# Listing the rows of expert blocks: one-hot products in PSUM instead of a scattered table in DRAM

## The edit

Each slot number is split into its row within a block and its block. For each 128 tokens, VectorE makes a one-hot matrix of the row (`row_hot`, 128 x 128) and one of the block multiplied by id and by weight (`blk_val`, 128 x 94); TensorE multiplies the two and sums all 32 products in one PSUM bank, in four groups of eight. The id is summed as its difference from the pad row's id, and `pad_f` is added when it is read. The table in DRAM, its 32 indirect stores and its read back are gone. `list_blocks` stands later in VectorE's order. The `b1` table moves from `mem` to the space of `acc`; its first half is loaded when the first eight base tiles are stored, its second half when the last eight are, and the load of `b2`'s first half stands ahead of that.

```diff
--- before.py
+++ after.py
-        B1_AT = B2_AT + E * D
-        LATE_AT = B1_AT + E * 2 * F
+        LATE_AT = B2_AT + E * D + E * 2 * F
...
-        b1_all = view(mem, B1_AT, E, 2 * F)
+        b1_all = view(acc_again, 0, E, 2 * F)
...
+        row_hot = view(r0, 8192, 2, GROUP, P)
+        blk_val = sb("blk_val", [P, 2, GROUP, 2 * NBLK])
...
-            sp.wait_ge(s["ids_stored"], 16 * TOPK * NT)
-            sp.dma_start(pair_r[:].rearrange("j p o -> j (p o)"),
-                         pair_dram.rearrange("(j p) o -> j (p o)", p=P)).then_inc(s["ids_loaded"], 16)
-
+            sp.wait_ge(s["early_stored"], 16 * NT // 2)
+            sp.dma_start(b1_all[:, 0:E // 2], r_b1[0:E // 2].unsqueeze(0).to_broadcast([P, E // 2, 2 * F])).then_inc(s["loaded_b1"], 16)
             sp.wait_ge(s["sh_ready"], SH * FC * B)
-            sp.dma_start(b1_all[:, 0:E // 2], r_b1[0:E // 2].unsqueeze(0).to_broadcast([P, E // 2, 2 * F])).then_inc(s["loaded_b1"], 16)
             for j in range(SLOTS):
                 load_down(j, j)
             sp.wait_ge(s["so_ready"], NT)
+            sp.dma_start(b2_all[:, 0:E // 2], r_b2[0:E // 2].unsqueeze(0).to_broadcast([P, E // 2, D])).then_inc(s["loaded_b2"], 16)
+            sp.wait_ge(s["late_stored"], 16 * NT // 2)
             sp.dma_start(b1_all[:, E // 2:E], r_b1[E // 2:E].unsqueeze(0).to_broadcast([P, E // 2, 2 * F])).then_inc(s["loaded_b1"], 16)
-            sp.dma_start(b2_all[:, 0:E // 2], r_b2[0:E // 2].unsqueeze(0).to_broadcast([P, E // 2, D])).then_inc(s["loaded_b2"], 16)
...
-            pool.wait_ge(s["slots_ready"], 1)
-            pool.wait_ge(s["pair_made"], 1)
-            pool.wait_ge(s["weights_ready"], TOPK)
-            pool.wait_ge(s["id_zero"], 16)
-            for k in range(TOPK):
-                for t in range(NT):
-                    pool.indirect_dma_start(out=pair_dram, out_offset=bass.IndirectOffsetOnAxis(slot[:, k, t:t + 1], 0),
-                                            in_=pair[:, k, t, :], in_offset=None).then_inc(s["ids_stored"], 16)
-
             def store_base(t):
                 pool.wait_ge(s["so_added"], t + 1)
-                pool.dma_start(out[t * P:(t + 1) * P, :], acc[:, t]).then_inc(s["base_stored"], 16)
+                pool.dma_start(out[t * P:(t + 1) * P, :], acc[:, t]).then_inc(s["early_stored" if t < NT // 2 else "late_stored"], 16)
...
                 dve.tensor_copy(slot[:], slot_f[:]).then_inc(s["slots_ready"], 1)
+                dve.wait_ge(s["slots_ready"], 1)
+                dve.tensor_scalar(slot[:], slot[:], P - 1, None, ALU.bitwise_and).then_inc(s["slots_ready"], 1)
+                dve.wait_ge(s["slots_ready"], 2)
+                dve.tensor_copy(slot_row[:], slot[:]).then_inc(s["slotrow_made"], 1)
+                dve.wait_ge(s["slotrow_made"], 1)
+                dve.tensor_tensor(slot_blk[:], slot_f[:], slot_row[:], ALU.subtract).then_inc(s["slotrow_made"], 1)
+                dve.tensor_tensor(slot_id[:], early_f[:].unsqueeze(1).to_broadcast([P, TOPK, NT]), slot_row[:],
+                                  ALU.subtract).then_inc(s["slotrow_made"], 1)
+                dve.wait_ge(s["slotrow_made"], 2)
+                dve.tensor_scalar(slot_blk[:], slot_blk[:], 1.0 / P, None, ALU.mult).then_inc(s["slotrow_made"], 1)
+
+            def spread_pairs(g):
+
+                k, tiles = g // 2, slice(g % 2 * GROUP, (g % 2 + 1) * GROUP)
+                dve.wait_ge(s["slotrow_made"], 4)
+                dve.wait_ge(s["weights_ready"], TOPK)
+                since(dve, s["group_listed"], g - 1)
+                dve.tensor_tensor(row_hot[:, g % 2], row_f[:].unsqueeze(1).to_broadcast([P, GROUP, P]),
+                                  slot_row[:, k, tiles].unsqueeze(2).to_broadcast([P, GROUP, P]),
+                                  ALU.is_equal).then_inc(s["rowhot_made"], 1)
+                since(dve, s["blkval_made"], 2 * g)
+                dve.tensor_tensor(blk_hot, iota_f[:, 0:NBLK].unsqueeze(1).to_broadcast([P, GROUP, NBLK]),
+                                  slot_blk[:, k, tiles].unsqueeze(2).to_broadcast([P, GROUP, NBLK]),
+                                  ALU.is_equal).then_inc(s["blkhot_made"], 1)
+                dve.wait_ge(s["blkhot_made"], g + 1)
+                for o, value in enumerate((slot_id, weight)):
+                    dve.tensor_tensor(blk_val[:, g % 2, :, o * NBLK:(o + 1) * NBLK], blk_hot,
+                                      value[:, k, tiles].unsqueeze(2).to_broadcast([P, GROUP, NBLK]),
+                                      ALU.mult).then_inc(s["blkval_made"], 1)
+
+            def list_ids():
+
+                dve.wait_ge(s["ids_listed"], 1)
+                dve.tensor_scalar(ids[:], ps[:, SIDE_BANK[0], 0:NBLK], pad_f[:, 0:1], None, ALU.add).then_inc(s["ids_ready"], 1)
+                dve.tensor_copy(row_w[:], ps[:, SIDE_BANK[0], NBLK:2 * NBLK]).then_inc(s["ids_ready"], 1)
...
             hidden_shared(9)
-            list_blocks()
+            spread_pairs(0)
             hidden_rests(8)
             hidden_rests(9)
+            spread_pairs(1)
             hidden_shared(10)
             hidden_rests(10)
+            spread_pairs(2)
             hidden_shared(11)
             hidden_rests(11)
-            add_shared(2, every)
+            spread_pairs(3)
+            list_blocks()
+            add_shared(2, range(2))
+            list_ids()
+            add_shared(2, range(2, LT))
             for i in range(12, 16):
                 hidden_shared(i)
                 hidden_rests(i)
-            dve.wait_ge(s["idst_ready"], 1)
-            dve.tensor_copy(ids[:], ps[:, SIDE_BANK[0], 0:NBLK]).then_inc(s["ids_ready"], 1)
-            dve.tensor_copy(row_w[:], ps[:, SIDE_BANK[0], NBLK:2 * NBLK]).then_inc(s["ids_ready"], 1)
...
+            def list_pairs(g):
+
+                pe.wait_ge(s["rowhot_made"], g + 1)
+                pe.wait_ge(s["blkval_made"], 2 * (g + 1))
+                if g == 0:
+                    pe.wait_ge(s["cnt_made"], 1)
+                for i in range(GROUP):
+                    mm = pe.matmul(ps[:, SIDE_BANK[0], 0:2 * NBLK], row_hot[:, g % 2, i], blk_val[:, g % 2, i],
+                                   start=(g == 0 and i == 0), stop=(g == 2 * TOPK - 1 and i == GROUP - 1))
+                mm.then_inc(s["ids_listed" if g == 2 * TOPK - 1 else "group_listed"], 1)
...
             up_shared(10)
+            list_pairs(0)
             up_shared(11)
+            list_pairs(1)
             up_shared(12)
+            list_pairs(2)
+            list_pairs(3)
             down_shared(2)
             up_shared(13)
             up_shared(14)
             up_shared(15)
-            pe.wait_ge(s["place_made"], 1)
-            pe.wait_ge(s["ids_loaded"], 16)
-            for o in range(2):
-                mm = pe.transpose(ps[:, SIDE_BANK[0], o * NBLK:(o + 1) * NBLK], pair_r[:, :, o], ident[0:NBLK, 0:NBLK])
-            mm.then_inc(s["idst_ready"], 1)
             down_shared(3)
```

More of the change, by code:

```diff
@@ L43 @@
 CROWS = 8
+GROUP = NT // 2
 XD = DR + 2 * DS
@@ L52, in bass_xattn_scan_moe_kernel @@
     xn_dram = nc.dram_tensor("xn_scratch", [T + P, D], F32, kind="Internal").ap()
-    pair_dram = nc.dram_tensor("pair_of_slot", [NBLK * P, 2], F32, kind="Internal").ap()
     cm_dram = nc.dram_tensor("cm_rows", [B, DS, L], F32, kind="Internal").ap()
@@ L200, in bass_xattn_scan_moe_kernel @@
         wsum = sb("wsum", [P, NT])
-        pair = sb("pair", [P, TOPK, NT, 2])
-        pad_i = sb("pad_i", [NBLK, P], I32)
-        iota_i = sb("iota_i", [P, 48], I32)
+        row_i = sb("row_i", [P, P], I32)
+        row_f = sb("row_f", [P, P])
         iota_f = sb("iota_f", [P, 48])
@@ L206, in bass_xattn_scan_moe_kernel @@
         tok_f = sb("tok_f", [P, NT])
+        pad_f = sb("pad_f", [P, 1])
+        early_f = sb("early_f", [P, NT])
+        weight = sb("weight", [P, TOPK, NT])
+        slot_row = sb("slot_row", [P, TOPK, NT])
+        slot_blk = sb("slot_blk", [P, TOPK, NT])
+        slot_id = sb("slot_id", [P, TOPK, NT])
+        row_hot = view(r0, 8192, 2, GROUP, P)
+        blk_val = sb("blk_val", [P, 2, GROUP, 2 * NBLK])
         half_i = sb("half_i", [P, 2 * ((NBLK + 3) // 2)], I32)
@@ L223, in bass_xattn_scan_moe_kernel @@
         slot_f = sb("slot_f", [P, TOPK, NT])
-        slot = sb("slot", [P, TOPK, NT], U32)
+        slot = sb("slot", [P, TOPK, NT], I32)
         blk_cmp = sb("blk_cmp", [P, NBLK, E])
+        blk_hot = blk_cmp[:].rearrange("p j e -> p (j e)")[:, 0:GROUP * NBLK].rearrange("p (g j) -> p g j", j=NBLK)
         blk_f = sb("blk_f", [P, NBLK])
@@ L231, in bass_xattn_scan_moe_kernel @@
         blk_slot = sb("blk_slot", [P, NBLK], I32)
-        pair_r = sb("pair_r", [NBLK, P, 2])
         ids = sb("ids", [P, NBLK], U32)
@@ L236, in bass_xattn_scan_moe_kernel @@
         names = """
-        waits_passed loaded_first loaded_scan loaded_b1 loaded_b2 loaded_shared loaded_sdown id_zero
+        waits_passed loaded_first loaded_scan loaded_b1 loaded_b2 loaded_shared loaded_sdown
```

(52 more changed lines are left out.)

## The program it belongs to

```python
aff = sigmoid(einsum('bsd,de->bse', x, wa))
topk_p, topk_i = top_k(aff, 2)
topk_p = topk_p / sum(topk_p, axis=-1, keepdims=True)
combine = sum(one_hot(topk_i, 16) * topk_p[..., None], axis=2)
routed = einsum('bsed,bse->bsd', experts_all(x, rg, rgb, rw1, rb1, rw2, rb2), combine)
shared = sum(experts_all(x, sg, sgb, sw1, sb1, sw2, sb2), axis=2)
return x + shared + routed
# one expert: (gelu(x @ g + gb) * (x @ w1 + b1)) @ w2 + b2
```

## The kernel as it stood

| what | value |
|---|---|
| median of 3 runs | 1017.57 us (1014.06 to 1025.63) |
| the profiled execution, its time and its span | 1011.75 us and 1010.0 us |
| busy: PE, DVE, POOL, ACT | 810.1, 655.4, 611.7, 502.6 us |
| mean granted clock of TensorE | 0.924 |
| routed loop, from 720 us to the end | about 290 us |

### Its profile

How to read it: one execution, slowest core, us unless ns; L and a number is a source line. 1 busy time by engine, 2 the same in 40 slices (tenths; PEclk the granted TensorE clock), 3 DMA queues, 4 the chain that set the end, 5 groups by cost and what they waited for, 6 DMA issues and landing times.

```text
span 1010.0 us, 14383 instructions
## 1 busy us (share of the span) xinstructions
PE 810.1 (80%) x3968; PEld 551.1 (55%) x3969; DVE 655.4 (65%) x675; ACT 502.6 (50%) x813; POOL 611.7 (61%) x519
## 2 busy tenths in 40 slices
PE   5998167777777777777448898898899999999991
PEld 2432166666666676666436676786445444454440
DVE  2768989999998999899778766722123323333330
ACT  2667179887886788688322342201233333333330
POOL 2225649998998899899645444376244443544431
PEclk9986579999998899899859999999999999999996
DMA  5010021121111132120132011067867777886533
GB/s 156 1 46 2 0 86 61 43 57 46 45 53 53 42 109 66 41 59 1 43 125 84 1 43 42 1 168 275 320 163 192 179 216 188 210 227 166 92 42 42
DMA packets 33523, 95.50 MB, mean 95 GB/s; under 512 B 6129, under 2 KB 6304, under 8 KB 30144
## 3 DMA queue, kind: packets, MB, share of 16 engines
q1 hardware_dynamic: 20448, 65.42, 19.4%
q0 software_dynamic: 13024, 29.45, 14.4%
HBM read 122.16 MB, written 21.45 MB: 142 GB/s over the span
## 4 chain that ended last, share of the span: by engine, by line
PE 36%; DVE 7%; POOL 6%; issue 4%; DMA 4%; ACT 1%; DVEq 0%; POOLq 0%; ACTq 0%
PE ps L1494 15%; PE ps L1511 7%; DVE r L939 3%; POOL pair_of_slot L532 3%; PE ps L1361 2%; PE ps L1362 2%; PE ps L1363 2%; PE ps L1485 2%; DMA out<-sg,ids 2%; PE ps L1318 2%; PE ps L1305 1%; DVE r L993 1%; DMA mem<-in_r_b 1%; PE ps L1353 1%; PE ps L1502 1%
## 5 line engine op out<-in xcount | busy, mean ns | idle before, releaser
L473 POOL TENSOR_TENSOR r<-r,mem 128x512 f32<-128x512 f32 x224 | 293.0, 1338 | 6.8 <-DVE r L939 6.6
L939 DVE TENSOR_TENSOR_SCAN r<-r,ps 128x1024 f32<-128x1024 f32 x128 | 285.7, 2271 | 12.3 <-PE ps L1318 4.9
L1305 PE MATMUL ps<-ident,mem 128*128 128x128 f32 x1024 | 141.8, 284 | 73.9 <-DVE r L939 63.2
L681 ACT ACTIVATE r<-mem,nega 128x511 f32<-128x511 f32 x256 | 169.6, 712 | 40.6 <-DVE r L939 38.8
L1494 PE MATMUL ps<-r,mem 128*128 x376 | 170.9, 598 | 0.5 <-ACT mem L796 0.4
L1305 PEld LDWEIGHTS ps<-ident,mem 128*128 128x128 f32 x1024 | 115.5, 145 | 99.2 <-issue 95.8
L573 POOL DMA_INDIRECT out<-sg,ids x47 | 74.2, 1579 | 145.5 <-DMA out<-sg,ids 96.8
L1318 PE MATMUL ps<-ident,r 128*128 128x128 f32 x1024 | 145.7, 283 | 16.5 <-DVE acc L956 10.6
L1318 PEld LDWEIGHTS ps<-ident,r 128*128 128x128 f32 x1024 | 120.6, 145 | 24.9 <-issue 10.5
L689 ACT ACTIVATE mem<-mem,bc 128x512 f32<-128x512 f32 x192 | 123.7, 707 | 18.6 <-PE ps L1305 18.6
L1494 PEld LDWEIGHTS ps<-r,mem 128*128 128x128 f32 x376 | 71.8, 192 | 90.5 <-issue 90.5
(11 more groups left out here) (167 smaller groups left out, 1073.8 us busy)
## 6 DMA issues: line engine op xcount, KB each, us to landing
r<-in_r_up SPq DMA_DIRECT2D x47, 1024.0 KB
mem<-in_r_down SPq DMA_DIRECT2D x47, 512.0 KB
mem<-cm_rows SPq DMA_DIRECT2D x64, 256.0 KB, 3.2
mem<-in_r_b SPq DMA_DIRECT2D x4, 2048.0 KB, 12.6
r<-in_x SPq DMA_DIRECT2D x4, 1024.0 KB, 4.9
xn_scratch<-r SPq DMA_DIRECT2D x16, 256.0 KB, 2.2
out<-acc POOLq DMA_DIRECT2D x16, 256.0 KB, 4.5
mem<-in_ctx_t SPq DMA_DIRECT2D x4, 512.0 KB, 8.3
```

Of the source, the lines that this page charges most:

```text
L473: pool.tensor_tensor(state[:, k % 2, ec], state[:, k % 2, ec], cb[:, k % CROWS], ALU.mult).then_inc(s["weighed_p"], 1)
L681: act.activation(decay[:, k % 2, ec, 1:L], delta[:, ec, b * L + 1:(b + 1) * L], ACT.Exp, scale=nega[:, ec, n:n + 1]).then_inc(s["decay_rea ...
L939: dve.tensor_tensor_scan(state[:, half, ec:ec + 2].rearrange("p e l -> p (e l)"), decay[:, half, ec:ec + 2].rearrange("p e l -> p (e l)"), ...
L1305: mm = pe.transpose(ps[:, ec, lt * P:(lt + 1) * P], dbu_t[:, k % 2, lt, ec * P:(ec + 1) * P], ident[:])
```

## On the chip

Slower: a run takes 1.9% more time than it did.

| | before | after |
|---|---|---|
| median, 10 runs each | 1018.31 us | 1036.61 us |
| the profiled execution, its span | 1010.0 us | 1028.2 us |
| first counting product on TensorE (start) | 638.7 us | 639.3 us |
| shared work ends, the next bias load is issued | 709.3 us | 721.3 us |
| first bias add of the routed loop | 720.3 us | 739.1 us |

The ratio of after to before is 1.0194, with a 95% interval of 1.0146 to 1.0242. It compares undisturbed runs alone, so it isn't the quotient of the medians.

A forecast was written before the change was run, and what follows sets the result against it. TensorE was taken to set the pace in the shared work, with the bias load as next limit before the routed loop. Shared work 5 us later plus bias 3 us made 8 us longer: 1025 us, range 1014 to 1035.

The forecast's parts named there:

- no change beyond 1%: Whole kernel: time within 1% of before, chance 0.54; slower by over 1% had 0.37, faster by over 1% 0.09.
- the two places where it said the time would be lost: Shared work on TensorE, ending about 5 us later, and the b1 load waiting for the base rows' store, 3 us more.
- the overlap on VectorE: Shared stage: VectorE's one-hot work, some 10 us, fits into its idle time.
- a small wait: Shared stage: TensorE waits briefly for the last one-hot tile; no size of its own, counted in the 5 us.
- what the removed wait gives back: TensorE's wait for the id table's read back, 3.7 us, goes away; about 2 us of it are real gain.
- the bias load behind the store: Before the routed loop: store 5 to 6 us, then b1 load 6 to 7; 12 to 13 for 10, 3 more.
- The products: TensorE's gapless shared stretch: 32 float products, two passes each, 64 passes at 0.11 us cost 7 us.
- about 5 us later: End of the shared work: its delay from added products and a small wait, together with the removed id table wait.
- The early ids: Start of the routed loop: earlier ids gain nothing, since the loop waits for the bias and not for them.
- 5 + 3: Forecast sum: shared work ends 5 us later, bias path takes 3 us more, so 8 us longer.

## Review

### Why the prediction was wrong

The prediction said 1025 us, in a range of 1014 to 1035, and named as its likeliest case no change beyond 1%. It was 1036.6 us against 1018.3, 1.9% slower. The direction was right, and the two places where it said the time would be lost were right. Wrong was the overlap on VectorE: its one-hot work was said to fit into its idle time and to leave TensorE "a small wait", and it cost 6.5 us. Two more terms were mis-sized: what the removed wait gives back, and the bias load behind the store.

**The main cause.** The kernel got slower because three costs stand on the path ahead of the routed loop: the one-hot products on TensorE (7.1 us), a wait of TensorE for VectorE's last one-hot tiles with the low clock behind it (6.5 us), and the wait of the `b1` load for the base rows' store (6.7 us). The removed id table gave only 3.6 us back. TensorE's stretch from the counting products to the end of the shared work grew by 11.5 us, from 70.6 to 82.1. The wait from there to the first bias add grew by 6.7 us, from 11.1 to 17.8. Together these are the 18.2 us by which the spans differ. With `b1` at its old place again, the second part fell to 9.9 us and the kernel took 1029.3 us. With TensorE's wait in the products also removed, and VectorE's list of blocks out of the way of its adds, the first part fell to 75.5 us and the kernel took 1021.4 us, where the kernel before took 1014.3 us when measured beside it: still 1.0061 of it (1.0022 to 1.0099).

**The products: right.** The prediction took 64 passes at 0.11 us, 7 us, from a row of four short passes. A group of 16 passes at the full clock took 1.76 us, four of them 7.0, and in a kernel without the wait for the one-hot tiles, making every product twice lengthened the stage by 7.05 us. The Trainium skill, "FP8 and Floating Point Precision", section "TensorE Precision Notes", has true FP32 as four passes through the array. The trace counts two instructions for each float product; whether each of them runs two of those passes, no row here shows.

**The wait for the last one-hot tile: mis-sized, and the largest miss.** The prediction had "a small wait" in a shared stage that ends "about 5 us later", and said of VectorE's 10 us that they fit into its idle time. In sum they do, but not in order: the last group's tiles stand behind the remainder of a hidden tile, for which VectorE first waits 3.28 us for ScalarE, and TensorE has nothing ahead of that group in its own order. VectorE's rows of the kernel after:

```profile
...
672.14 0.69 DVE L1003 TENSOR_TENSOR split<-mem,split 128x512 fp32r<-128x512 f32 x1 [3.28 <-ACT split L723]
672.75 1.22 DVE L1091 TENSOR_TENSOR r<-row_f,slot_row 128x1024 f32<-128x1024 f32 x1
...
```

The tiles could have been made in those 3.28 us, as the second group's products, which had to leave the buffer, were done at 665.4 us; no run tried that order. TensorE waited 3.0 us, and behind that its granted clock was 0.51, which cost another 3.5 us: 1.9 in the group and 1.6 in the eight products after it. Putting the group behind the next down stage, with the list of blocks behind that stage's adds, won 6.6 us, about this sum (0.2 us of it lie ahead of the products). With the wait ahead of this group the clock fell in both traces that have it. In the five traces where the group stands elsewhere and has no such wait it was 1.00 through the rest of the stage, so the low clock would not have come anyway. That it came from the wait alone is not shown, as the edit that removed the wait also moved the group. The Trainium skill, "TensorE: Matmul & The Clock Gate", "Part 1: The HAM clock gate", says that the array's clock is gated down when it has been idle and released by activity. The trace of the kernel after agrees: 1.00 ahead of the wait, 0.51 behind it, and 0.97 from 682 to 690 us.

**What the removed wait gave back: mis-sized, in the other direction.** The prediction counted 2 of the 3.7 us for the id table, since the last hidden tile was ready only at 696.4 us. That part holds: in the kernel after TensorE still waits 1.7 us there for the last hidden tiles. It left out the low clock behind the removed wait, 0.50 and then 0.65 from 696.5 to 700.5 us, in which eight products started about 0.43 us apart and not 0.23. That is another 1.6 us, and in all 3.6 us came back.

**The bias behind the store: mis-sized.** The prediction gave 12 to 13 us to the store and the load behind it, hence 3 us more. Its two terms, 5 to 6 and 6 to 7 us, in fact add up to 11 to 13, or 1 to 3 us more than the load of 10.01 us; it took the upper end. The chain in the kernel after was 1.0 us from the end of the shared work to the issue of the last store, which the sum left out, 8.0 us of store (5 to 6 had been given) and 7.7 us of load (6 to 7): 16.7 us where 10.0 stood, so 6.7 us more and not 3. With the `b1` table, its waits and the order of its loads back as they were, the stretch from the end of the shared work to the first bias add fell from 17.8 to 9.9 us. The halved company did not make the store much faster: about 9 us with 4 MB of bias under way, 8.0 us with 2 MB.

**The rest.** The stretch from the first counting product to the shared product behind the next wait for VectorE (1.5 us) was 1.6 us longer than before (11.3 against 9.7 us), from a low clock that lasted longer. In the six other kernels with the one-hot products it was 11.1 to 11.3 us five times and 9.7 us once, and 9.7 in the one trace of before. Whether the change has a part in it stays open. So the sum is 1.6 for this stretch, 7.1 for the products, 3.0 + 3.5 for the wait and its clock, less 3.6 for the id table, and 6.7 for the bias: 18.3 us, which is the 18.2 within rounding. The prediction had 5 + 3.

**The early ids: right.** They are there at 687 us and not at 697, and nothing is won, as the loop waits for the bias.

### What to carry to other kernels

Work that ran on an idle engine and its queue for free, here 32 indirect stores, is not cheap to replace when its substitute goes to the engine that sets the pace: count every pass at the pitch of the nearest short one. Read the idle time of a helper engine in its order and not as a sum, and look up for each new hand-over what the busy engine can do until it comes; here a wait of 3.0 us in a dense stretch went with 6.5 us of lost time, with the low clock behind it. A buffer that moves into space which is still to be stored puts a whole store ahead of its load, so ask for each moved buffer which transfer must now land first, and whether anything starts with it.

### What the runs showed of the hardware

Behind a single wait in a stretch that was otherwise without a gap TensorE's granted clock stood at about half: behind 3.0 us it was 0.51 in the trace after and behind 3.7 us 0.50 before. Behind 2.05 us it stayed at 1.00 in both traces that had it. The length of the wait does not settle it alone: behind the 1.7 us ahead of the counting products it fell too (0.69 from 640 to 645 us in the kernel before, 0.65 and then 0.66 from 640 to 650 us in the kernel after). And the cost of one and the same wait differs: the same group, after the same 3.0 us, took 3.66 us in one trace and 3.00 us in another.

A store of 256 KB from SBUF to DRAM, 2.6 us from issue to landing in the median of the kernel after, took 8.0 us when a 2 MB load had been issued 1 us ahead of it on another queue. With two such loads ahead of it, in the kernel with `b1` back in its old place, it took 9.3 us.

In the kernel before, the 32 indirect stores started 1.3 us apart from each other on GpSimd and took 42 us in all. By the two traces the shared work ended only 3.6 us later for that: the rest of it lay under TensorE's work.
